# Attention A with other guess updates, an earlier register load and moved filler matmuls

### What does this kernel compute?

```python
q, k, v = (heads(q), heads(k), heads(v))           # 8 batches, 16 heads of 8, 512 tokens
scores = jnp.einsum('bhqd,bhkd->bhqk', q, k) / math.sqrt(DK)
topk = max(1, int((1.0 - SPARSITY) * s))           # 51 of 512
top_vals, _ = jax.lax.top_k(scores, topk)
threshold = top_vals[..., -1:]
sparse_scores = scores * (scores >= threshold)
max_score = jnp.max(sparse_scores, axis=-1, keepdims=True)
exp_scores = jnp.exp(sparse_scores - max_score)
attn = exp_scores / (jnp.sum(exp_scores, axis=-1, keepdims=True) + 1e-09)
out = jnp.einsum('bhqk,bhkd->bhqd', attn, v)
```

### Which lines change?

The two ends of a bracket (`low`, `high`), each with a mask, become two points: the current one and one `other`, replaced by the last point when the count crossed the target. The first update takes `other` from the spacing, the later ones run the secant through both. The updates after the second and third pass are split into `bracket` and `next_move`. The register load of the flag (`look`) stands between the two halves of the second update, and the third update stands after the `keep` and `store_score` of tile 13 and no longer after those of tile 15. A guess has a place of its own for each round. In TensorE's first half of a step, tiles 0 to 6 get a `warm` matmul each (two for tile 0); in the second half only the scores of tiles 2 to 6 keep theirs (before, 2 to 15).

```diff
+    WARM_SCORES = 7
+    WARM_FIRST = 2
+    LAST_UPDATE_AT = 13
...
-                    if exists(s, -1):
+                    if exists(s, -1) and j < WARM_SCORES:
                         warm(score_ps[j % SB][:], 1)
...
+                if j <= SECOND_MIX_AT:
+                    warm(score_ps[j % SB][:], WARM_FIRST if j == 0 else 1)
                 pe.wait_ge(above_ready, GT * b + j + 1)
...
+            def first_move(local, s, r):
+
+                now, after = point[r][:, 0], point[r][:, 1]
                 at, off = now[:, 0, :], now[:, 1, :]
+                dve.wait_ge(counted, ROUNDS * GT * s + GT)
+                dve.wait_ge(guess_set, s + 1)
+                local.then_wait(dve.tensor_scalar(off, signs[:, r, 0, :], -0.5, CW / 2 - MIDDLE, ALU.mult, ALU.add))
+                local(dve.tensor_tensor(far[:], off, off, ALU.mult))
+                local.then_wait(dve.tensor_tensor(move[:], off, spacing[:, bass.ds(s * GT, GT)], ALU.mult))
+                local.then_wait(dve.scalar_tensor_tensor(far[:], far[:], NEAR, move[:], ALU.is_gt, ALU.mult))
+                dve.tensor_tensor(after[:, 0, :], at, far[:], ALU.add).then_inc(guess_ready, 1)
+                local(dve.tensor_scalar(other[:, 1, :], off, -BEYOND, None, ALU.mult))
+                local(dve.scalar_tensor_tensor(other[:, 0, :], move[:], 1.0 + BEYOND, at, ALU.mult, ALU.add))
+
+            def bracket(local, s, r, k):
+
+                now, last = point[r][:, k], point[r][:, k - 1]
+                off = now[:, 1, :]
                 dve.wait_ge(counted, ROUNDS * GT * s + GT * (k + 1))
                 local.then_wait(dve.tensor_scalar(off, signs[:, r, k, :], -0.5, CW / 2 - MIDDLE, ALU.mult, ALU.add))
...
+                local(dve.tensor_tensor(far[:], off, off, ALU.mult))
+                local.then_wait(dve.tensor_tensor(product[:], off, last[:, 1, :], ALU.mult))
+                local(dve.scalar_tensor_tensor(far[:], far[:], NEAR, off, ALU.is_gt, ALU.mult))
+                local.then_wait(dve.tensor_scalar(crossed[:], product[:], 0.0, None, ALU.is_lt))
+                local.then_wait(dve.copy_predicated(other[:], crossed[:].unsqueeze(1).to_broadcast([P, 2, GT]), last))
+                local.then_wait(dve.tensor_tensor(span[:], now, other[:], ALU.subtract))
+
+            def next_move(local, s, r, k):
+
+                now, after = point[r][:, k], point[r][:, k + 1]
+                local.then_wait(dve.reciprocal(move[:], span[:, 1, :]))
+                local.then_wait(dve.tensor_tensor(move[:], move[:], far[:], ALU.mult))
+                local.then_wait(dve.tensor_tensor(move[:], move[:], span[:, 0, :], ALU.mult))
+                dve.tensor_tensor(after[:, 0, :], now[:, 0, :], move[:], ALU.subtract).then_inc(guess_ready, 1)
...
                 if has_scores:
-                    new_guess(local, s, r, 1)
+                    bracket(local, s, r, 1)
                 if has_tops:
-                    settle(local, b, b_ring)
+                    some = look(local, b)
+                if has_scores:
+                    next_move(local, s, r, 1)
+                if has_tops:
+                    settle(some, b, b_ring)
...
                     if has_last and j == TOKEN_AT:
                         store_token(local, s - 2)
-                if has_scores:
-                    new_guess(local, s, r, 2)
+                    if has_scores and j == LAST_UPDATE_AT:
+                        bracket(local, s, r, 2)
+                        next_move(local, s, r, 2)
```

More of the change, by code:

```diff
@@ L831, in attend_a @@
     MIDDLE = TOPK - 4.5
-    REACH = 24.0
+    NEAR = 13.0
+    BEYOND = 2.0
     with Stage(nc, name) as st:
@@ L844, in attend_a @@
         number = st.sbuf("number", [P, GT])
-        guess = [st.sbuf(f"guess{r}", [P, 2, GT]) for r in range(RING)]
-        low = st.sbuf("low", [P, 2, GT])
-        high = st.sbuf("high", [P, 2, GT])
+        point = [st.sbuf(f"point{r}", [P, ROUNDS + 1, 2, GT]) for r in range(RING)]
+        other = st.sbuf("other", [P, 2, GT])
         span = st.sbuf("span", [P, 2, GT])
         move = st.sbuf("move", [P, GT])
-        mask = st.sbuf("mask", [P, 3, GT], I32)
+        far = st.sbuf("far", [P, GT])
+        product = st.sbuf("product", [P, GT])
+        crossed = st.sbuf("crossed", [P, GT], I32)
         top = st.sbuf("top", [P, GT, 8])
@@ L1087, in count @@
                     act.wait_ge(counted, ROUNDS * GT * s + GT * k + j - 1)
-                act.activation(sign[j % 2][:], score[r][:, j, :], ACT.Sign, bias=guess[r][:, 0, j:j + 1], scale=-1.0,
+                act.activation(sign[j % 2][:], score[r][:, j, :], ACT.Sign, bias=point[r][:, k, 0, j:j + 1], scale=-1.0,
                                accum_out=signs[:, r, k, j:j + 1]).then_inc(counted, 1)
@@ L1162, in set_guess @@
             def set_guess(g, r):
-                pool.tensor_copy(guess[r][:, 0, :], first_guess[:, bass.ds(g * GT, GT)]).then_inc(guess_set, 1)
+                pool.tensor_copy(point[r][:, 0, 0, :], first_guess[:, bass.ds(g * GT, GT)]).then_inc(guess_set, 1)
             def step(s, si, m):
@@ L1188, in store_score @@
                                   accum_out=row_max[:, r, j:j + 1]).then_inc(score_stored, 1)
-            def new_guess(local, s, r, k):
-                now = guess[r]
+            def first_move(local, s, r):
+                now, after = point[r][:, 0], point[r][:, 1]
                 at, off = now[:, 0, :], now[:, 1, :]
+                dve.wait_ge(counted, ROUNDS * GT * s + GT)
[7 more added lines that the diff above has]
+                local(dve.scalar_tensor_tensor(other[:, 0, :], move[:], 1.0 + BEYOND, at, ALU.mult, ALU.add))
@@ L1194, in new_guess @@
+            def bracket(local, s, r, k):
+                now, last = point[r][:, k], point[r][:, k - 1]
+                off = now[:, 1, :]
                 dve.wait_ge(counted, ROUNDS * GT * s + GT * (k + 1))
-                if k == 0:
-                    dve.wait_ge(guess_set, s + 1)
                 local.then_wait(dve.tensor_scalar(off, signs[:, r, k, :], -0.5, CW / 2 - MIDDLE, ALU.mult, ALU.add))
-                local(dve.tensor_scalar(mask[:, 0, :], off, 0.0, None, ALU.is_gt))
-                local(dve.tensor_scalar(mask[:, 1, :], off, 0.0, None, ALU.is_le))
@@ L1200, in new_guess @@
[L1200 to L1222, removed]
@@ L1223, in new_guess @@
-                dve.copy_predicated(at, mask[:, 2, :], move[:]).then_inc(guess_ready, 1)
+                local(dve.tensor_tensor(far[:], off, off, ALU.mult))
[3 more added lines that the diff above has]
+                local.then_wait(dve.copy_predicated(other[:], crossed[:].unsqueeze(1).to_broadcast([P, 2, GT]), last))
@@ L1229, in count_last @@
                     dve.wait_ge(guess_ready, ROUNDS * (b + 1))
-                dve.tensor_scalar(above[j % MB][:], score[ring][:, j, :], guess[ring][:, 0, j:j + 1], 0.0,
+                dve.tensor_scalar(above[j % MB][:], score[ring][:, j, :], point[ring][:, LAST, 0, j:j + 1], 0.0,
                                   ALU.is_gt, ALU.add, accum_out=number[:, j:j + 1]).then_inc(above_ready, 1)
@@ L1278, in exact, with look @@
                                 local.then_wait(dve.tensor_tensor(part[2], exact_rest[:], part[1], ALU.subtract))
-            def settle(local, b, ring):
+            def look(local, b):
                 dve.wait_ge(bad_summed, b + 1)
@@ L1284, in settle @@
                 local.then_wait(dve.tensor_reduce(bad_any[:], bad_rows[:], AX_X, ALU.max))
-                some = dve.value_load(bad_any[0:1, 0:1], min_val=0, max_val=2 * P)
+                return dve.value_load(bad_any[0:1, 0:1], min_val=0, max_val=2 * P)
+            def settle(some, b, ring):
                 with dve.If(some > 0):
@@ L1316, in step @@
                     if has_scores and j == UPDATE_AT:
-                        new_guess(local, s, r, 0)
+                        first_move(local, s, r)
                     if has_tops:
```

### What did one profiled run look like?

How to read it: one execution, slowest core, us unless ns; L and a number is a source line. 1 busy time by engine, 2 the same in 40 slices (tenths; PEclk the granted TensorE clock), 3 DMA queues, 4 the chain that set the end, 5 groups by cost and what they waited for, 6 DMA issues and landing times. The chain is left out here.

```text
span 3569.8 us, 54739 instructions
## 1 busy us (share of the span) xinstructions
PE 3005.7 (84%) x14007; PEld 1361.6 (38%) x14007; DVE 2552.0 (71%) x7119; ACT 2135.0 (60%) x5392; POOL 518.1 (15%) x892
## 2 busy tenths in 40 slices
PE   4468878788887887878888689979999999977999
PEld 2023323233232332323323333336666666643333
DVE  5678888898989898888995654436666666657333
ACT  4657777777777777777773433335555555543333
POOL 4000000000000000000000100004444444430000
PEclk9578989889898898988988899989999999999999
DMA  2100000000000000000000000001111111110000
GB/s 89 35 14 7 14 8 14 14 8 14 7 14 14 8 14 7 14 14 8 14 0 24 33 0 0 0 18 47 42 46 44 42 42 47 42 47 0 6 9 9
DMA packets 63505, 74.07 MB, mean 21 GB/s; under 512 B 11152, under 2 KB 53184, under 8 KB 62496
## 3 DMA queue, kind: packets, MB, share of 16 engines
q1 hardware_dynamic: 63264, 71.72, 7.4%
HBM read 46.52 MB, written 8.39 MB: 15 GB/s over the span
## 5 line engine op out<-in xcount | busy, mean ns | idle before, releaser
L1088 ACT ACTIVATE attend_a_sign<-attend_a_score,attend_a_guess 128x512 bf16<-128x512 f32 x1536 | 1086.7, 712 | 334.4 <-DVE attend_a_guess L1223 312.1
L981 PE MATMUL attend_a_score_psum<-attend_a_above,a_minus_big 128*128 128x512 bf16 x512 | 239.6, 468 | 256.2 <-DVE attend_a_top L1234 158.3
L1653 ACT ACTIVATE attention_b_prob<-attention_b_score_psum,attention_b_neg_max 128x512 f32<-128x512 f32 (+3 forms) x512 | 263.8, 524 | 306.6 <-DVE attention_b_neg_max L1688 306.6
L1293 DVE SCALAR_TENSOR_TENSOR attend_a_score<-attend_a_score,attend_a_threshold 128x512 f32<-128x512 f32 x512 | 380.6, 748 | 51.6 <-DVEq L1288 51.6
L1760 POOL TENSOR_TENSOR attention_b_prob<-attention_b_prob,attention_b_inverse 128x512 f32<-128x512 f32 (+3 forms) x512 | 354.8, 719 | 410.3 <-DVE attention_b_inverse L1693 410.3
L1230 DVE TENSOR_SCALAR_CACHE_REDUCE attend_a_above<-attend_a_score,attend_a_guess 128x512 bf16<-128x512 f32 x512 | 369.5, 736 | 62.4 <-PE attend_a_score_psum L982 29.9
L600 DVE TENSOR_TENSOR f_experts_scaled<-f_experts_act_out,f_experts_spread_psum 128x512 f32<-128x512 f32 x256 | 176.1, 688 | 308.3 <-ACT f_experts_act_out L571 308.1
L1187 DVE TENSOR_SCALAR_CACHE_REDUCE attend_a_score<-attend_a_score_psum 128x512 f32<-128x512 f32 x512 | 350.5, 687 | 52.7 <-PE attend_a_score_psum L968 51.3
L571 ACT ACTIVATE f_experts_act_out<-f_experts_hidden_psum,f_b 128x512 f32<-128x512 f32 x256 | 175.8, 687 | 343.4 <-PE f_experts_hidden_psum L519 343.4
L1234 DVE MAX8 attend_a_top<-attend_a_score_psum 128x8 f32<-128x512 f32 x512 | 354.3, 695 | 0.0
L1008 PE MATMUL attend_a_turned_psum<-main_ident,attend_a_score 128*128 128x128 f32 x2048 | 337.3, 287 | 0.0
(11 more groups left out here) (282 smaller groups left out, 4606.5 us busy)
## 6 DMA issues: line engine op xcount, KB each, us to landing
attention_b_xn<-b_xn_T SPq DMA_DIRECT2D x64, 256.0 KB
attention_b_weights<-in_b_weights SPq DMA_DIRECT2D x64, 192.0 KB, 2.5
attend_a_query<-query_parts SPq DMA_DIRECT2D x288, 32.0 KB
attend_a_key<-key_parts SPq DMA_DIRECT2D x288, 32.0 KB
f_w_T<-in_w_T SPq DMA_DIRECT2D x4, 1280.0 KB
attention_b_weights_out<-in_b_weights SPq DMA_DIRECT2D x64, 64.0 KB, 1.9
key_parts<-project_a_key_cut SPq DMA_DIRECT2D x8, 384.0 KB, 2.5
query_parts<-project_a_query_cut SPq DMA_DIRECT2D x8, 384.0 KB, 2.5
```

Of the source, the lines that this page charges most:

```text
L981: pe.matmul(score_ps[j % SB][:], w["minus_big"][:], above[j % MB][:], start=True, stop=False)
L1088: act.activation(sign[j % 2][:], score[r][:, j, :], ACT.Sign, bias=guess[r][:, 0, j:j + 1], scale=-1.0, accum_out=signs[:, r, k, j:j + 1]) ...
L1293: dve.scalar_tensor_tensor(score[ring][:, j, :], score[ring][:, j, :], threshold[:, ring, j:j + 1], score[ring][:, j, :], ALU.is_ge, ALU.m ...
L1653: act.activation(held(a, k), scored(a, k), ACT.Exp, bias=neg_max[:, a, k:k + 1], scale=-1.0, accum_out=total[:, a, k:k + 1]).then_inc(exp_ ...
```

### How fast was the old version?

| what | before |
|---|---|
| median of 3 runs | 3583.81 us |
| the profiled execution, its time and span | 3572.05 us, 3569.8 us |
| 300 to 1740 us, in attention A: steps of the loop | 26, so 55.4 us each |
| the same stretch, busy: VectorE, TensorE, ScalarE | 1278.08, 1178.20, 1090.02 us of 1440.00 |
| the same stretch, granted TensorE clock | 0.90 |
| ScalarE waiting for an updated guess, same stretch | 264.6 us, 52 times |
| TensorE's sixteen mixing matmuls (L1023), in the second half of a step, at 950.50 us | 1.92 us |

### What happened to the run time?

About level: a run takes 0.31% less time than it did.

The changed kernel takes 3566.4 us, the median of five runs (3561.66 to 3572.98), against 3583.81 us. The ratio of the two kernels on record is 0.9969, with a 95% interval of 0.9955 to 0.9982 (the two medians alone give 0.9951). So it is faster by 0.3%, a small gain clear of noise, where 2.8% were forecast. The profiled execution took 3572.98 us, its span 3569.2 us.

A forecast was written before the change was run, and what follows sets the result against it. VectorE, busy 89% of a 55.4 us step, was taken to bound attention A's loop; 0.85 + 0.3 + 0.6 + 0.7 + 0.8 = 3.25 us a step, about 100 us in 31 steps, gave 3482 us, range 3450 to 3522.

The forecast's parts named there:

- the second update: VectorE's second update: two chain links go, but the flag's load waits for TensorE; 0.3 us off, between 0.7 off and 0.2 on.
- should not take over: ScalarE was expected not to become the bound, as its passes end some 2 us before their updates.
- The first update: VectorE's first update, 1.81 us: from 14 instructions to 7, four of them chained, estimated at 0.95 us; 0.85 us off a step.
- the third: VectorE's third update, 2.64 us: two chain links go and two pairs in between hide the guess's hand-over; about 0.6 us off.
- The fillers removed from the second half: Nine fillers fewer take TensorE off the limit; most of VectorE's 1.2 us wait for scores goes, 0.8 us off a step.
- the wait for the recomputed scores: First half: TensorE's clock stays up, so most of VectorE's 0.8 us wait for the cut goes; 0.7 us off a step.
- The feared way to a slower kernel: Secant misses rows the bracket caught; exact path on two or three tiles a step, about 10 us each: 3700 us or more; slower: 0.04.

### Why was the prediction wrong?

The forecast was 3482 us (3450 to 3522), from a sum of 3.25 us off each of 31 steps; the kernel took 3566.4 us, 0.3% faster than before (3583.81).

**The main cause is the early load of the flag,** the register load that was moved into the middle of the second update. With the load put back behind the second update, and all else of the change kept, the kernel took 3499.92 us (ratio to the kernel before 0.9789, against 0.9969 for the change as made). Put alone into the kernel before, the early load made it slower by 2.7%, 3670.7 us. It costs in two ways. VectorE now waits for TensorE's sum of the bad rows in the middle of an update (27.3 us in 26 steps) and then for the load (18.3 us), where before it idled 39.4 us behind the load. And the second guess comes out later, only 0.3 us ahead of VectorE's next work on the softmax, where it was 1.7 us. ScalarE starts its third pass on that guess and stores the row maxima only after three tiles of that pass, so TensorE, which needs the maxima for the next half, stands idle for 1.4 us a step instead of 0.6. With the maxima stored after one tile, and the load still early, the kernel took 3517.16 us: of the 66 us that putting the load back gives, some 49 go through that store.

**The step that failed** is that the second update was summed on VectorE alone ("I count 0.3 off, between 0.7 off and 0.2 on") and that ScalarE "should not take over". On VectorE itself the term was at the edge of its range: the place of the second update, between the two halves of a step, grew from 4.21 to 4.40 us in the mean of 27 steps, 0.19 on, and only in a step at the full clock did it go from 4.18 to 3.92, 0.26 off. But the forecast did not follow the guess to its consumer, and put that at nothing. ScalarE did not become the bound; one store on it came late, because it stands in order behind work that waits for the guess. What this did to TensorE is the 36.7 us of its wait for the maxima. The row for it was in the trace before: there TensorE already waited 15.2 us for them, 0.6 a step.

**What was right.** The first update got 0.84 us shorter (0.85 forecast), the third 0.59 (0.6). The fillers removed from the second half were booked at 0.8 us a step, from VectorE's wait for scores. With the load put back, taking them out is worth 46 us, or 1.5 us in each of 31 steps, as much as that wait loses (56.8 us with them, 17.3 without). Against the kernel before, where the wait was 30.7 us, it lost 0.6 us a step; what the fillers alone cost there, no run shows. With the load put back the mean step lost 2.83 us (55.65 to 52.82) where 3.25 had been summed, and 3499.92 us lies inside the forecast's range. That is in part luck: the wait for the recomputed scores gave nothing, and about 0.7 us a step came from a shorter wait at the end of a loop round (last section), which no term held. In the change as made that shorter wait is 17.8 us, as much as the whole kernel gained.

The feared way to a slower kernel was rows that the new secant misses, so that the exact path (a slow search, taken when a guess was too far off) runs often. That did not occur. But the exact path was not absent before, as the forecast and the description of the kernel before have it: it ran for one tile in the second step, in both kernels alike and in every other profiled run, before the stretch from 300 us on. One row of it, before and after:

```profile
245.69 0.69 DVE L1267 MAX8 attend_a_exact_top<-attend_a_below 128x8 f32<-128x512 f32 x1
```

```profile
242.90 0.69 DVE L1274 MAX8 attend_a_exact_top<-attend_a_below 128x8 f32<-128x512 f32 x1
```

It cost more than the 10 us a tile that the forecast put on it: in that step the place between the halves took 26.8 us before and 28.6 after, instead of some 4.

### What carries over to other kernels?

Before a load, a wait or an update is moved in an engine's order, follow its result to the consumer, and look at what stands in order behind that consumer and who waits for it: here some 0.3 us hoped for on VectorE made a store on ScalarE late and TensorE idle. An idle time that is hidden in a row of waits (39.4 us behind a load) can be the cheapest place for it, if what is put there must wait for another engine. Filler matmuls belong only where an engine has time for them: put back in this kernel's second half they raised the granted clock from 0.90 to 0.94 and the time from 3566.4 to 3598.72 us.

### What did the runs show of the hardware?

TensorE stayed at the low clock while its rows show no idle time: 24.00 us of 24.00 busy at a granted 0.50 from 548 to 572 us of the changed kernel, until the sixteen mixing matmuls, which began at 569.95 us. The Trainium skill, "TensorE: Matmul & The Clock Gate", Part 1, says that "the default state is throttled, and activity releases the throttle"; this stretch alone neither bears that out nor refutes it, since no run shows what kept the clock low in it or what brought it back.

At the end of each round of the loop (three steps) VectorE waited 3.2 us on average before the first mask (25.9 us in 8 rounds, put down to "remote" in the waits); in the changed kernel it is 1.0 us (8.1 us in 8 rounds). That is 17.8 us in the stretch that no term of the forecast held. The early load alone in the kernel before left it at 3.2 us (22.4 us in 7). The Trainium skill, "Runtime: NRT & Kernel Launch", section "Instruction fetch mechanics", says that a taken branch to code that isn't held makes the engine fetch it before it goes on. VectorE's shorter program would fit that. But no run here changed the length of the program alone, and in the changed kernel the third update no longer stands right ahead of the end of a round either, so the cause is open.
